# A fused four-block model on one core: the expert loop in a new layout, second-layer weights read by TensorE at register addresses

## The diff under test

`second_weights` and its buffer `w2s` are gone: TensorE loads the table of experts into registers of its own (`hold`), and `answer` reads `w2e` at a register address, four times for each tile. `w1s` has four buffers instead of two. The transposes of the eight first-layer blocks (`early_expert`) move into the last pass of the second third, their copies to ScalarE. The second pair's memory work begins between the first pair's steps, its third sum, norm and routing move into the loop; routing uses PSUM bank 3, and tiles are turned through bank 0 alone. In the loop the tile numbers at which other work stands are new: the gathered rows are summed at `j` 12 and 13 instead of 8 to 11, the last norm goes over into the next pair. Gathers go block by block, with a semaphore for each two blocks, and the last pair is summed, normed and stored in quarters. Results are stored from `y` instead of `got`. `x3` has a buffer for each pair.

```diff
-        w1s = part("middle", "w1s", 2, FH + 4)
-        w2s = part("middle", "w2s", 2, FH + D)
+        w1s = part("middle", "w1s", 4, FH + 4)
...
             def gather(k):
...
-                for a in range(2):
-                    for t in range(NT):
+                for t in range(NT):
+                    for a in range(2):
                         pool.indirect_dma_start(got[:, a, t * D:(t + 1) * D], None, os_d[k % 2],
-                                                bass.IndirectOffsetOnAxis(idx[:, k, a, t:t + 1], 0)).then_inc(s2("gathered"), 16)
+                                                bass.IndirectOffsetOnAxis(idx[:, k, a, t:t + 1], 0)).then_inc(s2(f"gathered{t // 2}"), 16)
...
             def first_weights(g):
-                if g >= 2:
-                    dve.wait_ge(s2("hT"), 4 * (g - 1))
+                if g >= 4:
+                    dve.wait_ge(s2("hT"), 4 * (g - 3))
...
-            def second_weights(g):
-                if g >= 2:
-                    dve.wait_ge(s2("os"), g - 1)
-                dve.tensor_copy(w2s[:, g % 2, :], w2e[:, :, :].rearrange("p e f -> p (e f)")[:, bass.ds(expert(g) * (FH + D), FH + D)])\
-                    .then_inc(s2("w2s"), 1)
...
-                dve.tensor_tensor(os_[:, j, :], banks(6 + g % 2)[:, 0:D], w2s[:, g % 2, FH:], ALU.add).then_inc(s2("os"), 1)
+                dve.tensor_tensor(os_[:, j, :], banks(6 + g % 2)[:, 0:D], w2e[:, :, :].rearrange("p e f -> p (e f)")[:, bass.ds(expert(g) * (FH + D) + FH, D)], ALU.add).then_inc(s2("os"), 1)
...
-                    if prev >= 0:
-                        if j in (8, 9):
-                            fourth_sum(prev, 0, (first, last)[j - 8])
-                        if j in (10, 11):
-                            fourth_sum(prev, 1, (first, last)[j - 10])
...
+                    if k >= 1:
+                        if j in (12, 13):
+                            fourth_sum(prev, (first, last)[j - 12])
...
+            for q in range(4):
+                fourth_sum(PAIRS - 1, quarters[q])
+                tail_stats("yn", quarters[q])
+                if q:
+                    tail_apply("yn", quarters[q - 1])
+                    tail_scaled(quarters[q - 1])
+                    tail_stats("x4", quarters[q - 1])
...
             def answer(g):
                 pe.wait_ge(s2("hT"), 4 * (g + 1))
-                pe.wait_ge(s2("w2s"), g + 1)
+                if g == 0:
+                    pe.wait_ge(s2("tg"), 4)
                 if g >= 2:
                     pe.wait_ge(s2("os"), g - 1)
                 for m in range(4):
-                    mm = pe.matmul(banks(6 + g % 2)[:, 0:D], hT[g % 2][:, m * P:(m + 1) * P], w2s[:, g % 2, m * P:(m + 1) * P],
+                    mm = pe.matmul(banks(6 + g % 2)[:, 0:D], hT[g % 2][:, m * P:(m + 1) * P], w2e[:, :, :].rearrange("p e f -> p (e f)")[:, bass.ds(expert(g) * (FH + D) + m * P, P)],
                                    start=(m == 0), stop=(m == 3))
                 mm.then_inc(s2("o"), 1)
...
+            def early_expert(n):
+                if n == 0:
+                    pe.wait_ge(once("e_loaded"), 16 * (len(small_late_loads) + len(expert_loads)))
+                if n >= 4:
+                    pe.wait_ge(once("early_copied"), n - 3)
+                for m in range(4):
+                    mm = pe.transpose(banks(turn_bank(n))[:, m * P:(m + 1) * P], w1n[:, n, m, :], ident[:, :])
+                mm.then_inc(once("early_turned"), 1)
...
+            def hold(k):
+                pe.wait_ge(s2("tables"), k + 1)
+                held[k] = [pe.value_load(tab[0:1, k % 2, n:n + 1], min_val=0, max_val=8 ** 7 - 1) for n in range(4)]
+
+            def expert(g):
+                k, j = divmod(g, MT)
+                return (held[k][j // 7] // 8 ** (j % 7)) % 8
```

More of the change, by code:

```diff
@@ L286, in program @@
         y = part("front", "y", T)
-        x3 = [part("front", f"x3_{o}", T) for o in range(2)] + [over("x3_2", "x_tc", 0, T)[:, :]]
+        x3 = [part("front", f"x3_{o}", T) for o in range(2)] + [over("x3_2", "x_tc", 0, T)[:, :], part("middle", "x3_3", T)]
         rw = part("late", "rw", 5, NT, E)
@@ L1296, in place, with place_tables @@
                 dve.sem_inc(s2("placed"), 1)
+            def place_tables(k):
+                done = lambda n: dve.wait_ge(s2("place"), 16 * k + n)
                 done(11)
@@ L1304, in place, with place_shares @@
                 dve.tensor_copy(tab[:, k % 2, :], packed).then_inc(s2("tables"), 1)
+            def place_shares(k):
+                done = lambda n: dve.wait_ge(s2("place"), 16 * k + n)
                 dve.tensor_tensor(second_of, chosen, wide3(slot[:, 1, :]), ALU.is_equal).then_inc(s2("place"), 1)
@@ new lines, in answered, with fourth_sum @@
+                dve.tensor_tensor(os_[:, j, :], banks(6 + g % 2)[:, 0:D], w2e[:, :, :].rearrange("p e f -> p (e f)")[:, bass.ds(expert(g) * (FH + D) + FH, D)], ALU.add).then_inc(s2("os"), 1)
+            def fourth_sum(k, ts):
+                for q in sorted({t // 2 for t in ts}):
+                    dve.wait_ge(s2(f"gathered{q}"), 64 * (k + 1))
+                if ts[0] == 0:
+                    dve.wait_ge(s2("place"), 16 * (k + 1))
+                    if k:
+                        dve.wait_ge(s2("stored"), 16 * k)
+                for n, t in enumerate(ts):
+                    at = slice(t * D, (t + 1) * D)
+                    dve.scalar_tensor_tensor(out=y[:, at], in0=got[:, 0, at], scalar=w_ab[:, k, 0, t:t + 1], in1=x3[k][:, at],
+                                             op0=ALU.mult, op1=ALU.add).then_inc(s2("y_sum"), 1)
+                for n, t in enumerate(ts):
+                    at = slice(t * D, (t + 1) * D)
+                    dve.wait_ge(s2("y_sum"), 16 * k + 2 * ts[0] + n + 1)
+                    dve.scalar_tensor_tensor(out=y[:, at], in0=got[:, 1, at], scalar=w_ab[:, k, 1, t:t + 1], in1=y[:, at],
+                                             op0=ALU.mult, op1=ALU.add).then_inc(s2("y_sum"), 1)
+                dve.wait_ge(s2("y_sum"), 16 * k + 2 * ts[-1] + 2)
@@ L1367, in _, with tail_stats @@
             every = range(NT)
-            experts(0)
-            experts(2)
+            def tail_stats(name, ts):
+                k, q = PAIRS - 1, ts[0] // 2
+                for t in ts:
+                    dve.bn_stats(stat6[:, 1, t, :], y[:, t * D:(t + 1) * D]).then_inc(s2(name + "_stats"), 1)
+                dve.wait_ge(s2(name + "_stats"), NT * k + 2 * q + 2)
+                for t in ts:
+                    dve.bn_aggr(stat2[:, 1, t, :], stat6[:, 1, t, :]).then_inc(s2(name + "_var"), 1)
@@ new lines, in tail_apply @@
+            def tail_apply(name, ts):
+                k, q = PAIRS - 1, ts[0] // 2
+                dve.wait_ge(s2(name + "_root"), k + q + 1)
+                dve.reciprocal(stat1[:, 1, ts[0]:ts[-1] + 1], stat1[:, 1, ts[0]:ts[-1] + 1]).then_inc(s2(name + "_rstd"), 1)
+                dve.wait_ge(s2(name + "_rstd"), k + q + 1)
+                for t in ts:
+                    dve.tensor_scalar(y[:, t * D:(t + 1) * D], y[:, t * D:(t + 1) * D], stat2[:, 1, t, 0:1], stat1[:, 1, t:t + 1],
+                                      ALU.subtract, ALU.mult).then_inc(s2(name), 1)
@@ new lines, in tail_scaled @@
+            def tail_scaled(ts):
+                k, q = PAIRS - 1, ts[0] // 2
+                part_y = y[:, ts[0] * D:(ts[-1] + 1) * D]
+                y3 = part_y.rearrange("p (t d) -> p t d", d=D)
+                dve.wait_ge(s2("yn"), NT * k + 2 * q + 2)
+                dve.tensor_tensor(y3, y3, gamma_r[:, :].unsqueeze(1).broadcast_to([P, 2, D]), ALU.mult).then_inc(s2("scaled"), 1)
+                dve.wait_ge(s2("scaled"), 3 * (k + q) + 1)
+                dve.tensor_tensor(y3, y3, beta_r[:, :].unsqueeze(1).broadcast_to([P, 2, D]), ALU.add).then_inc(s2("scaled"), 1)
+                dve.wait_ge(s2("scaled"), 3 * (k + q) + 2)
+                dve.tensor_tensor(part_y, part_y, x3[k][:, ts[0] * D:(ts[-1] + 1) * D], ALU.add).then_inc(s2("scaled"), 1)
+                dve.wait_ge(s2("scaled"), 3 * (k + q) + 3)
@@ L1399, in _ @@
             hold(0)
-            for g in range(3):
+            for g in range(4):
                 first_weights(g)
-            second_weights(0)
+            merge(1, 1)
             for k in range(PAIRS):
@@ L1406, in _ @@
                     g = MT * k + j
-                    if j == MT - 3 and nxt < PAIRS:
+                    if j == MT - 5 and nxt < PAIRS:
                         hold(nxt)
[L1409 to L1414, removed]
+                    if g + 4 < PAIRS * MT:
+                        first_weights(g + 4)
@@ new lines, in _ @@
+                    if k == 0:
+                        if j == 0:
+                            third_sum(1)
+                        if j in (1, 2):
+                            norm_stats("x3", 0, 1, x3[1], (first, last)[j - 1])
+                        if j in (3, 4):
+                            norm_apply("x3", 0, 1, x3[1], x3[1], (first, last)[j - 3])
```

(219 more changed lines are left out.)

213 lines of the change are left out of this document (100 added, 113 removed).

## The program it belongs to

```python
out_mem = _mlp(*upd, k_flat).reshape(x_in.shape)
g1 = jax.nn.sigmoid(out_swa @ lin1.T)
g2 = jax.nn.sigmoid(out_mem @ lin2.T)
out_merged = g1 * out_swa + g2 * out_mem
...
logits = jnp.einsum('bsd,ed->bse', tgt, Wr) + br          # E = 8
top_v, top_i = jax.lax.top_k(logits, 2)
top_w = jax.nn.softmax(top_v, axis=-1)
h = jax.nn.relu(jnp.einsum('bsd,efd->bsef', tgt, W1) + b1) # F = 512
o = jnp.einsum('bsef,edf->bsed', h, W2) + b2
tgt2 = jnp.einsum('bsed,bse->bsd', o, router_w)
return _layer_norm(tgt + tgt2, gamma, beta)
...
x = _layernorm(x + _L1_ffn_ref(x, ...), axis=-1)
```

## Where the time went without the edit

| from the page | |
|---|---|
| TensorE busy | 1137.2 us, 71% |
| VectorE busy | 831.5 us, 52% |
| ScalarE busy | 555.2 us, 35% |
| GpSimd busy | 217.3 us, 14% |

### Its profile

The page is one execution under the profiler, slowest core; times in us unless marked ns, Lnnn a source line. Parts: engine busy times, 40 slices in busy tenths (PEclk is TensorE's granted clock), DMA queues, the critical chain, the costliest instruction groups (busy, mean ns, idle before and its releaser), DMA issues. The chain is left out here.

```text
span 1591.0 us, 30124 instructions
## 1 busy us (share of the span) xinstructions
PE 1137.2 (71%) x12753; PEld 735.0 (46%) x12753; DVE 831.5 (52%) x2002; ACT 555.2 (35%) x1022; POOL 217.3 (14%) x280
## 2 busy tenths in 40 slices
PE   1685647978976978966978967487855887868760
PEld 1334424456433556423456425342434585767750
DVE  1473165771485781395771393414344354767464
ACT  0332215234435224435224432231332454445430
POOL 4000010000030000030000030002030307034403
PEclk9987657977987996997996995788877898989885
DMA  3220002000002000002000005000012113122211
GB/s 89 68 46 3 2 13 56 28 2 17 1 0 69 27 3 17 1 0 67 30 2 17 1 0 176 4 14 0 14 61 83 37 50 115 42 69 76 80 45 36
DMA packets 64191, 58.27 MB, mean 37 GB/s; under 512 B 16321, under 2 KB 51961, under 8 KB 63993
## 3 DMA queue, kind: packets, MB, share of 16 engines
q1 hardware_dynamic: 59960, 47.96, 10.3%
q0 software_dynamic: 4096, 8.40, 1.7%
HBM read 28.84 MB, written 21.63 MB: 32 GB/s over the span
## 5 line engine op out<-in xcount | busy, mean ns | idle before, releaser
L2586 PE MATMUL PS<-xt,middle 128*128 128x128 f32 x736 | 110.5, 298 | 41.9 <-DVE middle L1318 33.8
L482 POOL TENSOR_TENSOR dzsum<-dzsum,front 128x512 f32<-128x512 f32 x32 | 50.4, 1574 | 562.5 <-DVE front L998 562.5
L2586 PEld LDWEIGHTS PS<-xt,middle 128*128 128x128 f32 x736 | 98.6, 208 | 52.2 <-issue 38.6
L2017 PE MATMUL PS<-middle,late_host 128*32 128x512 f32 x960 | 107.5, 600 | 7.2 <-ACT middle L1526 4.2
L2596 PE MATMUL PS<-middle,hT 128*128 128x128 f32 x736 | 106.5, 293 | 0.0
L1830 ACT ACTIVATE hT<-PS,middle 128x128 f32<-128x128 f32 x368 | 104.8, 377 | 4.0 <-PE PS L2596 2.5
L2596 PEld LDWEIGHTS PS<-middle,hT 128*128 128x128 f32 x736 | 99.5, 208 | 6.9 <-issue 6.9
L548 POOL DMA_INDIRECT middle<-os_d,idx x64 | 62.7, 980 | 200.7 <-DMA os_d<-middle 180.9
L1318 DVE COPY middle<-middle 128x516 f32 x92 | 39.7, 433 | 78.0 <-ACT hT L1830 74.9
L1966 PE MATMUL PS<-middle 32*32 32x64 f32 (+1 forms) x3072 | 52.2, 231 | 35.9 <-issue 35.9
L2293 PE MATMUL PS<-w,front 128*128 128x512 f32 x64 | 38.3, 683 | 42.0 <-DVE front L998 42.0
(11 more groups left out here) (455 smaller groups left out, 2513.4 us busy)
## 6 DMA issues: line engine op xcount, KB each, us to landing
middle<-v_pad SPq DMA_DIRECT2D x64, 135.0 KB, 2.9
xs_d<-_attn_hidden_states_dram SPq DMA_DIRECT2D x2, 1472.0 KB, 9.2
middle<-xs_d SPq DMA_DIRECT2D x4, 576.0 KB, 5.4
os_d<-middle SPq DMA_DIRECT2D x4, 576.0 KB, 3.9
x_tc<-_attn_hidden_states_dram SPq DMA_DIRECT2D x4, 512.0 KB, 4.0
x_d<-front SPq DMA_DIRECT2D x4, 512.0 KB, 2.6
x2T_d<-xe SPq DMA_DIRECT2D x4, 512.0 KB, 3.6
swaT_d<-front SPq DMA_DIRECT2D x4, 512.0 KB, 2.9
```

Of the source, the lines that this page charges most:

```text
L482: pool.tensor_tensor(dzsum[:, :], dzsum[:, :], dz[:, t % 2, :], ALU.add).then_inc(s("dzsum"), 1)
L2017: mm = pe.matmul(banks(bank)[DH * c:DH * c + DH], tap_w[:, c, FIRQ[k] + q, :], vs[:, c, b, at:at + L], start=(q == 0), stop=(4 * q + 3 == k))
L2586: mm = pe.matmul(banks(1 + g % 2)[:, m * P:(m + 1) * P], w1s[:, g % 2, m * P:(m + 1) * P], xt[:, g % 3, :], start=True, stop=True)
```

## Timing with the edit

Change in run time: -5.7%.

The change takes 1499.13 us (1496.24 to 1506.68, four runs) against 1591.72 us of the kernel before (four runs): ratio 0.9427, 95% interval 0.9379 to 0.9474. The profiled execution has a span of 1498.6 us, 92.4 us less than before.

What follows compares the result with a forecast made beforehand. In the last third's loop TensorE was taken to bound the kernel, held up by waits for VectorE's weight copies and gathers. Loop minus 50, tail minus 13, ahead of the loop minus 15: together 78 us, giving 1511 us, 1465 to 1565.

Steps and rivals of the forecast that it cites:

- The loop: The 92 expert tiles of the last third: from 325 us to 275 us, minus 50 us, once VectorE's order stops holding TensorE.
- TensorE's own work: In the loop over expert tiles: TensorE's busy time of 258.7 us remains as it was.
- register work: On TensorE's queue in the loop, four register addresses for each tile: about 15 us added.
- VectorE's copies of weights: In the loop, one of two causes named for TensorE's 66 us of waits; the 0.48 us copy leaves VectorE 92 times, 44 us.
- late gathers: In the loop, VectorE reaches gathers still being issued; 28 us from the answers' store to the last gather's landing.
- The tail behind the loop: After the loop, now 50 us: done by quarters behind the gathers, it ends about 37 us after the loop, minus 13 us.
- Ahead of the loop: Eight of sixteen weight transposes move into the second third, the second pair's preparation into the loop and between other work: minus 15 us.
- The way to slower: In the loop, 368 addresses cost TensorE 0.35 us each without overlap, 129 us; about 1636 us in all; slower given 0.08.

## Review

### Why the prediction was right in its outcome, and where its steps missed

**The main cause.** The new order of work and the deeper buffers made the kernel faster, 1591.72 to 1499.13 us; that TensorE reads the second layer's weights at register addresses, without VectorE's copies, did little. With VectorE's copies put back into the new layout the kernel took 1506.38 us (0.9444 of the time before, against 0.9427). With register addresses alone in the old layout it took 1584.26 us against 1594.24 of the kernel before, measured beside it (0.9941). In the new loop over the expert tiles the copies cost 2 us net (258.8 against 256.9), though they are 33 us of VectorE's work there: VectorE has over 100 us of idle time in that loop. Of the 68 us that the loop gained, the largest pieces tried singly are the two further buffers of the first layer's weights, 22 us, and the routing spread over tiles, 14.5 us; with two smaller ones of 5 and 2 us, 24 us stay open.

**The loop, forecast at minus 50 us, measured at minus 68.** The direction and the place were right. Three terms were off: TensorE's own work came out 26 us shorter than the prediction had it, register work 13 us, and 24 us of idle time stayed where it had none. That these errors partly cancel is luck.

- The prediction left TensorE's own 258.7 us as they were. They fell to 232.9 us, for 16 matmuls more. Part of this is the clock: the granted clock in the loop rose from 0.89 to 0.97 as the waits went. The Trainium skill ("TensorE: Matmul & The Clock Gate", Part 1) says that TensorE is throttled by default and that activity releases it; the trace agrees in direction (0.89 with 66 us of idle time in the loop, 0.97 with 24). Part is not the clock: with two buffers instead of four for the first layer's weights TensorE was busy 242.9 us, 10 us more, at the same 0.97. How the 25.8 us divide is open. The waits were thus paid twice, as idle time and as longer busy time beside it.
- It added 15 us for register work on TensorE. With constant addresses instead of register addresses the loop took 255.1 us instead of 256.9, about 2 us; in the change's trace TensorE stands twice, 3.1 us together, behind the load of the next pair's experts into its registers. The Trainium skill ("TensorE: Matmul & The Clock Gate", Part 1, on queue depths) gives TensorE a queue 64 instructions deep where VectorE has 8; no run here shows the depth, nor whether it is what hides the address work.
- It expected 275 us to be left with no waits at all; 24 us of idle time stayed, 6.2 us of it because the fourth pair's tiles came late, behind 16 gathers and 16 scatters in a row on GpSimd.

**What held TensorE before.** The prediction named VectorE's copies of weights, of both layers alike, and late gathers. One wait was larger than it saw, and one it missed. The first layer's matmuls (`hidden`) waited 33.8 us for the copy of that layer's weights, the second layer's not at all for theirs. With two buffers instead of four in the new layout the kernel took 1524.41 us, 25 us more than the change (0.9559 of the time before, against 0.9427), and that wait was back with 12.1 us. And 24 us of TensorE's idle time stood behind VectorE's routing of the next pair (12.6 us before the matmuls that rank its tokens, 11.3 us before the memory matmuls), which the prediction did not name. With the routing put together again the kernel took 1513.19 us, 14 us more (0.9502), and 17 us of waits for the routing stood in its loop. The late gathers, which it did name from a 28 us piece of the chain that ended last, were the small part: with their sums three tiles earlier the loop grew by 5 us. Of the 28 us that the chain showed, VectorE had waited 8.8 us and TensorE 9.0 (part of the 33.8); the chain passes through what ended last, and does not say how long the engine that bounds the loop went on beside it.

**The tail behind the loop, forecast at minus 13 us, measured at minus 8.3** (50.2 to 41.9 us). The last pair's quarters do start behind their gathers, but the sums of the last quarter begin at 1484.96 us, VectorE needs 10.3 us from there to the end of the last norm, and the store 3.4 us. The forecast of 37 us allowed too little for VectorE's work on the last quarters.

**Ahead of the loop, forecast at minus 15 us, measured at minus 16.3.** The size is right, but by luck, for over half of it came from a place that the prediction held to be neutral. 7.4 us lie in the preparation ahead of the loop. 8.9 us were gained before that, in the second third, into which the eight weight transposes were moved: work was added there, and the same eight gradient steps fell from 51.1 to 44.7 us in every trace with the new layout. The other 2.5 us mean nothing: the start of these steps lay between 1062.7 and 1072.4 us in the traces with the new layout, and at 1069.0 us before.

**The way to slower,** 368 addresses at 0.35 us each in TensorE's way, did not come about. The prediction took a bound from VectorE's rows as the price on TensorE; there 368 addresses came to 1.8 us in all.

### What to carry to other kernels

Ask of each copy that a change removes whether the engine that bounds the stage waited for it; here 92 copies, 33 us of VectorE's work in the loop, fitted into its idle time, while two more buffers for another copy were worth 22 us of the loop. Where two engines work in order, a long dependent sequence on one (here the routing) is worth cutting, its halves moved tiles apart and its results kept in a PSUM bank of their own (14.5 us of the loop). When waits of TensorE go, do not leave its busy time as it was in the sum: here it fell by 26 us, in part with the clock.

### What the runs showed of the hardware

**With work put into TensorE's gaps the same steps took less time.** In the last pass of the gradients, at the end of the second third, TensorE waits for VectorE in almost every one of eight steps. Timeline of one step before (start, us, engine, line, what):

```profile
1092.43 1.40 PE L2293 MATMUL PS<-w,front 128*128 128x512 f32 x2 [1.97 <-DVE front L998]
1093.62 1.91 PE L2310 MATMUL PS<-front 128*128 128x512 f32 x2
1095.33 1.64 PE L2286 MATMUL PS<-w1T,xe 128*128 128x512 f32 x2
1096.81 1.02 PE L2306 MATMUL PS<-front 128*128 128x512 f32 x2
1099.80 1.93 PE L2293 MATMUL PS<-w,front 128*128 128x512 f32 x2 [1.97 <-DVE front L998]
```

And after, with four transposes (L2432) in the gap:

```profile
1093.84 1.12 PE L2407 MATMUL PS<-w,front 128*128 128x512 f32 x2 [1.53 <-DVE front L1001]
1094.80 1.02 PE L2424 MATMUL PS<-front 128*128 128x512 f32 x2
1095.66 1.02 PE L2400 MATMUL PS<-w1T,xe 128*128 128x512 f32 x2
1096.52 1.02 PE L2420 MATMUL PS<-front 128*128 128x512 f32 x2
1097.38 0.60 PE L2432 MATMUL PS<-ident,middle 128*128 128x128 f32 x4
1099.51 0.70 PE L2407 MATMUL PS<-w,front 128*128 128x512 f32 x1 [1.53 <-DVE front L1001]
```

This step before takes 7.37 us, one of three such among the eight; others took 5.67 us before too, and after, none between the first and the last takes more than 5.68. The difference is the clock: in the step shown the granted clock was 0.50 (1.2 GHz) from 1093.6 to 1095.3 us, where a pair of matmuls takes 1.91 us, and 1.00 (2.4 GHz) from 1096.8 to 1097.9, where a pair takes 1.02. Over the eight steps the granted clock went from 0.87 to 1.00, before:

```profile
1069.00:1120.00 51.00, 35.59 (x64) 13.30 (x62) 23.79 (x35) 9.76 (x17) 10.50 (x8) 0.87 0.00 0
```

and after:

```profile
1066.40:1111.20 44.80, 32.61 (x97) 14.93 (x95) 23.84 (x36) 13.78 (x25) 10.52 (x9) 1.00 0.00 1
```

With 33 instructions more TensorE is busy 3 us less. The kernel with register addresses alone, which has the old order here, was at 0.87 too, and its eight steps took 51.1 us; in all six traces with the new order they took 44.7 us. That the transposes did it was not tried by itself: their copies on ScalarE came with them.
